# Token lists of the first two experts formed on chip in an attention and mixture-of-experts kernel

## What was changed

While the tiles run, the kernel sums, for experts 0 and 1, a table with the token of each list place: VectorE writes a one-hot matrix (place against rank) for each of the two, TensorE multiplies its four halves by a column of token numbers and one that marks a filled place, and VectorE adds the products up. After the last tile the first four gathers take their indices from this table; the last scatter follows them. The gate/up weights of both experts are loaded when the last tile's projections are done with their buffers, and are split by ScalarE and VectorE around the last tile's output projection. The zeroing of the padding moves to the start. The overflow table has its blocks across partitions, and two matmuls turn it into rows.

```diff
@@ sync
-            store_rows(Tile(T // 2 - 1, 1))
-            for q in x2_stored + xn_stored:
-                sp.wait_ge(q, CREDIT * DMA + T // 2 * DMA)
...
+            sp.wait_ge(sig["q_done"], T + CREDIT)
+            load_gu(0, raw_gu[0], gu_loaded[0])
+            sp.wait_ge(sig["k_done"], T + CREDIT)
+            load_gu(1, raw_gu[1], gu_loaded[1])
+            sp.wait_ge(sig["v_done"], T + CREDIT)
+            load_d(0, raw_d[0], d_loaded[0])
+            store_rows(Tile(T // 2 - 1, 1))
             sp.wait_ge(sig["o_done"], T + CREDIT)
-            load_gu(0, raw_gu[0], gu_loaded[0])
             load_c(0, c_loaded)
-            load_d(0, raw_d[0], d_loaded[0])
             load_cd(0, cd_loaded)
-            load_gu(1, raw_gu[1], gu_loaded[1])
             sp.wait_ge(lists_ready, 1)
-            for m in range(3):
-                load_idx(Expert(0, m))
+            load_idx(Expert(0, 2))
@@ gpsimd
-            scatter(Tile(T // 2 - 1, 1))
-            pool.wait_ge(scattered, T * (TOPK * DMA) + DMA)
-            pool.sem_inc(lists_ready, 1)
...
-            gather_rows(Expert(0, 0))
-            gather_rows(Expert(0, 1))
+            pool.wait_ge(first_ids_ready, 1)
+            for q in xn_stored:
+                pool.wait_ge(q, CREDIT * DMA + T // 2 * DMA)
+            settle(pool)
+            for e in range(2):
+                gather(xg[e][:, 0, :], first_ids[:, 2 * e:2 * e + 1]).then_inc(gathered[e], DMA)
+                gather(xg[e][0:CAP2, 1, :], first_ids[0:CAP2, 2 * e + 1:2 * e + 2]).then_inc(gathered[e], DMA)
+            scatter(Tile(T // 2 - 1, 1))
+            pool.wait_ge(scattered, T * (TOPK * DMA) + DMA)
+            pool.sem_inc(lists_ready, 1)
+            for q in x2_stored:
+                pool.wait_ge(q, CREDIT * DMA + T // 2 * DMA)
+            pool.wait_ge(added, ZEROED)
             gather_rows(Expert(0, 2))
@@ tensor
+            def first_lists(y):
+                pe.wait_ge(sig["hot2_done"], y.t + 1 + CREDIT)
+                for n in range(4):
+                    o = 3 * E + 2 * n
+                    last = nc.tensor.matmul(vl[:, o:o + 2], hot2[:, n // 2, n % 2 * P:(n % 2 + 1) * P], tokrow[:, :],
+                                            start=True, stop=True)
+                last.then_inc(sig["ids_done"], 1)
...
                 pe.wait_ge(sig["attnT_done"], t + 1 + CREDIT)
+                if mode == "loop":
+                    first_lists(z)
                 mm4(ko[:, :], attnT, wT["wo"]).then_inc(sig["o_done"], 1)
+                if mode == "last":
+                    first_lists(z)
...
             ranks(end)
+            first_lists(end)
...
+            def turn_meta():
+                pe.wait_ge(meta_part, 1)
+                for n in range(2):
+                    last = nc.tensor.matmul(vl[0:1, n * P:n * P + KMAX], meta_col[:, n:n + 1], ident[:, 0:KMAX],
+                                            start=True, stop=True)
+                last.then_inc(meta_turned, 1)
...
             turn_rows(Expert(0, 0))
+            turn_meta()
@@ scalar
             tiles(act, body)
+            for n in range(2):
+                act.wait_ge(gu_loaded[n], 2 * DMA)
+                copy(gu[n][0][:, :, :], raw_gu[n]).then_inc(early_hi, 1)
@@ vector
             cp_w("wo", 1, 3)
+            link(v.tensor_copy(tokrow[:, 0:1], tokpart[:, :]))
+            link(v.memset(tokrow[:, 1:2], -float(FAR)))
+            for n in range(2):
+                for part in range(2):
+                    for rows in (aT, aTc):
+                        last = v.tensor_copy(rows[n][part][:, :, CAP:2 * P],
+                                             chunks(zrow[:, 0:2 * (2 * P - CAP)], 2 * P - CAP))
+            last.then_inc(pads_zero, 1)
...
             def weigh(z):
                 t = z.t
+                dve.wait_ge(sig["sel_done"], t + 1 + CREDIT)
+                link(v.tensor_copy(sel2[:, :], sel[:, 0:2]))
...
                 link(v.tensor_tensor(slotb[:, :], vl[:, E:2 * E], run[:, :], ALU.add))
+                link(v.tensor_tensor(run[:, :], vl[:, 2 * E:3 * E], run[:, :], ALU.add))
+                link(v.tensor_tensor(rank2[:, :], slotb[:, 0:2], base_e[:, 0:2], ALU.subtract))
+                for e in range(2):
+                    last = v.tensor_scalar(hot2[:, e, :], place1[:, :], rank2[:, e:e + 1], sel2[:, e:e + 1],
+                                           ALU.is_equal, ALU.mult)
+                last.then_inc(sig["hot2_done"], 1)
...
+            def collect(z):
+                dve.wait_ge(sig["ids_done"], z.t + 1 + CREDIT)
+                link(v.tensor_tensor(gathered_ids[:, :, :], gathered_ids[:, :, :],
+                                     vl[:, 3 * E:3 * E + 8].rearrange("p (n two) -> p n two", two=2), ALU.add))
+                link(v.tensor_scalar_add(tokrow[:, 1:2], tokrow[:, 1:2], float(P)))
...
                 if mode != "last":
                     residual1(y)
+                if mode == "loop":
+                    collect(z)
...
             end = Tile(T // 2 - 1, 1)
+            for n in range(2):
+                dve.wait_ge(early_hi, n + 1)
+                v.tensor_tensor(gu[n][1][:, :, :], raw_gu[n], gu[n][0][:, :, :].bitcast(F32),
+                                ALU.subtract).then_inc(early_lo, 1)
+            v.memset(act_a[0:P - F2, 1, :], 0.0)
+            collect(end.ahead(-1))
             residual2(end)
...
             rows_of_lists(end)
+            collect(end)
+            v.scalar_tensor_tensor(out=first_ids[:, :], in0=gathered_ids[:, :, 0], scalar=float(FAR),
+                                   in1=gathered_ids[:, :, 1], op0=ALU.add, op1=ALU.add).then_inc(first_ids_ready, 1)
...
             gu_lo(Expert(0, 0))
+            block_table()
             rows_lo(Expert(0, 0))
+            block_rows()
```

More of the change, by code:

```diff
@@ L31 @@
 SMALL_SCALE = 0.05
-LINKS = 33
+LINKS = 37
 def most_blocks(experts, tokens, choices):
@@ L66, in perceiver_moe @@
     SPARE = 256
+    FAR = 4 * B * S
     STEP = P // 2
@@ L179, in perceiver_moe @@
         slotf = sb("slotf", [P, TOPK])
+        sel2 = sb("sel2", [P, 2])
+        place1 = sb("place1", [P, 2 * P], BF16)
+        rank2 = sb("rank2", [P, 2])
+        tokrow = sb("tokrow", [P, 2], BF16)
+        tokpart = sb("tokpart", [P, 1])
+        gathered_ids = sb("gathered_ids", [P, 4, 2])
+        first_ids = sb("first_ids", [P, 4], I32)
         slot = sb("slot", [P, 2, TOPK], I32)
@@ L186, in perceiver_moe @@
                  "ssub0_done ssub1_done sexp0_done sexp1_done sp0_done sp1_done av_done attnT_done o_done x2_done ln3_var ln3_rstd ln3_done "
-                 "logit_done lmax_done lexp_done sel_done rank_done slot_done").split()
+                 "logit_done lmax_done lexp_done sel_done rank_done slot_done hot2_done ids_done").split()
         sig = {n: sem(n) for n in names}
@@ L206, in perceiver_moe @@
         lists_empty = sem("lists_empty")
+        first_ids_ready = sem("first_ids_ready")
+        early_hi = sem("early_hi")
+        early_lo = sem("early_lo")
         probs_parts = [probs_buf[:, c * D:(c + 1) * D] for c in range(NC)]
@@ L211, in perceiver_moe @@
                    "wv": [v_sb[:, :], flat(qT), flat(attnT), flat(kT)], "wo": probs_parts}
-        stage_g = sb("stage_g", [E, D])
-        meta = sb("meta", [P, E])
+        stage = sb("stage", [P, D])
+        stage_g = stage[0:E, :]
+        hot2 = stage[:, 0:2 * P].bitcast(BF16).rearrange("p (e n) -> p e n", e=2)
         raw_gu = [flat(wT[n])[:, 0:2 * NC * FI].rearrange("p (c i) -> p c i", c=NC) for n in ("wq", "wk")]
@@ L250, in perceiver_moe @@
         pads_zero = sem("pads_zero")
-        meta_f = sb("meta_f", [1, 4, KMAX])
         meta_i = sb("meta_i", [1, 4, KMAX], I32)
         meta_half = sb("meta_half", [1, KMAX], I32)
+        meta_col = sb("meta_col", [P, 4])
+        meta_le = sb("meta_le", [P, E])
+        meta_part = sem("meta_part")
+        meta_turned = sem("meta_turned")
         sc = ctxT_buf[:, 0:E * E].rearrange("p (a b) -> p a b", b=E)
-        sc2 = ctxT_buf[:, E * E:2 * E * E].rearrange("p (a b) -> p a b", b=E)
         cnt = sb("cnt", [P, E])
@@ L262, in perceiver_moe @@
         cum = sb("cum", [P, E])
-        ordi = sb("ordi", [1, KMAX])
+        ordp = sb("ordp", [P, 1])
         lower = sb("lower", [P, E, E], BF16)
@@ L333, in __init__ @@
                 self.ring, self.round = m % 4, i + m // 4
+                self.early = isinstance(i, int) and self.e < 2
             def ahead(self, k):
@@ L544, in _ @@
                            allow_small_or_imprecise_dtypes=True).then_inc(pool_chain, 1)
-            nc.gpsimd.iota(ordi[:, :], [[1, KMAX]], base=0, channel_multiplier=0,
+            nc.gpsimd.iota(ordp[:, :], [[0, 1]], base=0, channel_multiplier=1,
+                           allow_small_or_imprecise_dtypes=True).then_inc(pool_chain, 1)
+            nc.gpsimd.iota(tokpart[:, :], [[0, 1]], base=0, channel_multiplier=1,
+                           allow_small_or_imprecise_dtypes=True).then_inc(pool_chain, 1)
```

(67 more changed lines are left out.)

## What the kernel has to compute

```python
x = x + cross_attention(layernorm(x), ctx, mask)
x = x + self_attention(layernorm(x), w_q, w_k, w_v, w_o)
h = layernorm(x)
logits = h @ gate_w.T
sel = top_k(sigmoid(logits), 4)
w = softmax(logits)[sel]; w = w / w.sum()
large = sum_e cw[e] * (silu(h @ Wg[e]) * (h @ Wu[e])) @ Wd[e]        # 32 experts, 192 wide
small = sum_c cw2[c] * (silu(h @ cWg[c]) * (h @ cWu[c])) @ cWd[c]    # 16 chunks, 128 wide, one per two experts
x = x + large + 0.05 * small
```

## The kernel as it stood

| what | value |
|---|---|
| median of 3 runs | 659.55 us (657.89 to 660.52) |
| profiled execution | 663.67 us, span 661.3 us |
| PE busy | 571.1 us, 86% of the span |
| VectorE (DVE) busy | 423.0 us, 64% |
| ScalarE (ACT) busy | 282.7 us, 43% |
| GpSimd (POOL) busy | 257.2 us, 39% |
| mean of one gate/up weight split on VectorE (L1431, gu_lo) | 1759 ns x16 |

### Profiler output for the unedited kernel

How to read it: one execution, slowest core, us unless ns; L and a number is a source line. 1 busy time by engine, 2 the same in 40 slices (tenths; PEclk the granted TensorE clock), 3 DMA queues, 4 the chain that set the end, 5 groups by cost and what they waited for, 6 DMA issues and landing times.

```text
span 661.3 us, 13930 instructions
## 1 busy us (share of the span) xinstructions
PE 571.1 (86%) x4734; PEld 488.4 (74%) x4735; DVE 423.0 (64%) x841; ACT 282.7 (43%) x464; POOL 257.2 (39%) x211
## 2 busy tenths in 40 slices
PE   4899898989898897309999999999999999899960
PEld 3587584848575765108999999999999998899850
DVE  2655848575766647485887667767878777686510
ACT  1431222323131311205676556756667666566310
POOL 5001030311203030262466656565676564754430
PEclk9999999989998999758999999999999999999985
DMA  8603030304121000537799999889999899977754
GB/s 304 232 1 114 3 116 1 114 0 113 32 81 35 13 33 1 155 86 221 202 234 228 241 265 217 215 187 253 254 234 226 214 228 268 265 195 180 161 75 146
DMA packets 95067, 101.57 MB, mean 154 GB/s; under 512 B 27853, under 2 KB 61645, under 8 KB 95008
## 3 DMA queue, kind: packets, MB, share of 16 engines
q1 hardware_dynamic: 81280, 78.36, 40.0%
q0 software_dynamic: 13760, 22.86, 19.0%
HBM read 87.75 MB, written 21.02 MB: 164 GB/s over the span
## 4 chain that ended last, share of the span: by engine, by line
PE 48%; issue 24%; DVE 9%; DMA 6%; POOL 6%; ACT 4%; SPq 1%; POOLq 0%; ACTq 0%; DVEq 0%
PE bank L950 11%; PE bank L912 10%; PE bank L924 5%; PE pair L924 5%; PE pair L912 5%; POOL list_scratch L573 3%; PE tpair L686 3%; PE bank L713 2%; PE bank L744 2%; DMA ctx_sb<-xn_scratch,idx 2%; PE tpair L886 2%; DMA x_scratch<-ctx_sb,back 1%; POOL x_scratch L611 1%; ACT gu_hi L1087 1%; DVE cgu_lo L1431 1%
## 5 line engine op out<-in xcount | busy, mean ns | idle before, releaser
L611 POOL DMA_INDIRECT x_scratch<-ctx_sb,back x64 | 127.3, 1989 | 115.4 <-DMA x_scratch<-ctx_sb,back 63.2
L523 POOL TENSOR_TENSOR rstd<-vare,neghalf 128x1 f32<-128x1 f32 x24 | 13.6, 566 | 190.5 <-DVE vare L1184 190.2
L598 POOL DMA_INDIRECT ctx_sb<-xn_scratch,idx x64 | 73.6, 1150 | 34.0 <-issue 25.8
L912 PE MATMUL bank<-xT_hi,gu_hi 128*128 128x208 f32 x256 | 72.9, 285 | 2.6 <-DVE probs_buf L1447 2.6
L912 PE MATMUL bank<-xT_hi,gu_lo 128*128 128x208 f32 x256 | 70.6, 276 | 0.0
L912 PE MATMUL bank<-xT_lo,gu_hi 128*128 128x208 f32 x256 | 70.5, 276 | 0.0
L886 PE MATMUL tpair<-ident,ctx_sb 128*128 128x128 f32 x128 | 33.2, 321 | 22.4 <-DMA ctx_sb<-xn_scratch,idx 22.4
L912 PEld LDWEIGHTS bank<-xT_hi,gu_hi 128*128 128x128 f32 x256 | 49.9, 195 | 3.3 <-DVE probs_buf L1447 2.6
L912 PEld LDWEIGHTS bank<-xT_lo,gu_hi 128*128 128x128 f32 x256 | 49.6, 194 | 0.0
L912 PEld LDWEIGHTS bank<-xT_hi,gu_lo 128*128 128x128 f32 x256 | 49.6, 194 | 0.0
L573 POOL DMA_INDIRECT list_scratch<-entry,slot x32 | 31.7, 992 | 40.6 <-DVE slot L1318 30.9
(11 more groups left out here) (228 smaller groups left out, 1581.1 us busy)
## 6 DMA issues: line engine op xcount, KB each, us to landing
wvT<-in_L_ffn_Wd_dram SPq DMA_DIRECT2D x33, 256.0 KB, 5.3
wvT<-in_L_ffn_Wd_dram SPq DMA_DIRECT2D x66, 128.0 KB, 6.1
ctx_sb<-in_ctx_dram SPq DMA_DIRECT2D x8, 1024.0 KB, 5.3
wqT<-in_L_ffn_Wg_dram SPq DMA_DIRECT2D x17, 384.0 KB, 3.5
wqT<-in_L_ffn_Wu_dram SPq DMA_DIRECT2D x17, 384.0 KB, 4.4
wkT<-in_L_ffn_Wg_dram SPq DMA_DIRECT2D x16, 384.0 KB
wkT<-in_L_ffn_Wu_dram SPq DMA_DIRECT2D x16, 384.0 KB
woT<-in_L_ffn_cWg_dram SPq DMA_DIRECT2D x17, 256.0 KB, 5.3
```

Source lines behind the costliest of these rows:

```text
L523: nc.gpsimd.tensor_tensor(rstd[:, col:col + 1], vare[:, col:col + 1], neghalf[:, :], ALU.pow).then_inc(sig[f"{n}_rstd"], 1)
L598: return nc.gpsimd.indirect_dma_start(dst, None, xn_dram, bass.IndirectOffsetOnAxis(ap=at, axis=0), bounds_check=B * S - 1, oob_is_err=False)
L611: return nc.gpsimd.indirect_dma_start(acc_dram, bass.IndirectOffsetOnAxis(ap=at, axis=0), src, None, compute_op=ALU.add)
L912: last = nc.tensor.matmul(dst, lhsT(pw, c), xT[px][:, c, x.par, :], start=(c == 0 and n == 0), stop=(c == NC - 1 and n == 2))
```

## Expected

The prediction took the join of the two stages, where TensorE does almost no work before the first expert, as the place of gain: 7.3 - 2 - 1.5, about 4 us off 659.55, gave 655.3 us, range 650 to 660.

## On the chip

New time over old: 1.0078, so slower.

| what | before | after |
|---|---|---|
| median | 661.25 us (16 runs) | 666.42 us (16 runs) |
| ratio, 95% interval | | 1.0078 (1.0052 to 1.0103) |
| profiled execution, span | 663.67 us, 661.3 us | 665.55 us, 663.6 us |
| PE busy | 571.1 us, 86% | 574.3 us, 87% |
| DVE busy | 423.0 us | 427.8 us |

The ratio is taken without one slow run of after (674.15 us). The change makes the kernel slower by about 5 us. There the two profiles differ by 4.8 us, and near 550 us by 4.7 us; that their spans differ by 2.3 us only is due to 2.4 us of late gather waits which the profiled execution of before had and that of after had not.

The account below looks back on a forecast made before the run.

Parts of the forecast that it names:

- 7.3 - 2 - 1.5: Whole kernel: 7.3 us kept at the join, less 2 us in loop tiles and 1.5 us for padding and table writes.
- The first expert's products start 8.8 us earlier: Join of the stages: the first expert's matmuls start at 292.1 us instead of 300.89 us, some 8.8 us earlier.
- 1 us was set down for the two weight splits: Before the last residual: two splits and a sum overrun 4.00 us by some 1 us, already held in the 8.8 us.
- The third expert's rows land near 303 us, so 7.3 us of the gain stay: Join of the stages: the third expert's scatter follows four gathers, rows land near 303 us, leaving 7.3 us of gain.
- Each loop tile costs 0.4 us, some 2 us in all: Six loop tiles: four small matmuls ahead of the output projection, some 0.4 us a tile, about 2.4, taken as 2 us.
- VectorE's new work fits nearly into its 0.88 us of idle time: Loop tiles: VectorE's added list work nearly fits its 0.88 us of idle time, within the 0.4 us a tile.
- The early padding costs 1.5 us at the start: Start: pad zeroing and two table writes, about 1.5 us, ahead of a context copy that had waited only 0.16 us.
- Strongest way to the other side, 1.6 us of wait in every tile, 664 us: Loop tiles: projection waits for one-hot products, 1.6 us or more each, 10 us in all, about 664 us; slower 0.09.

## Review

### Why the prediction was wrong

The prediction was 655.3 us, 4 us faster; the change measured 5.2 us slower (666.42 against 661.25 us; 666.11 against 662.00 us when it was run again). **The main cause: the tiles pay 4.0 us for the on-chip lists, and the 6.0 us by which the first expert starts earlier are lost again at the second, whose products wait 5.0 us for the third expert's rows.** From the last tile's output projection to the products that the third and fourth expert share, 63.0 us pass after the change and 62.6 us before it, so nothing of the gain reaches the steady state. Start up to the first tile's output projection +0.4, tiles +4.0, join of the stages +0.4: +4.8 us in the two profiles, beside the 5.2 and 4.1 us measured. (The prediction's own terms, 7.3 - 2 - 1.5, are 3.8 us and give 655.75 us, 0.45 us above its forecast.)

- *The first expert's products start 8.8 us earlier*: right in its mechanism, the size too large. They start 6.0 us earlier, counted from the last tile's output projection. Of the missing 2.8 us, 0.9 us stand ahead of the last ranks: VectorE reads them 18.2 us behind the last projection instead of 16.4, an increase of 1.9 us where 1 us was set down for the two weight splits, because the previous tile's scatter on GpSimd, later than before, also held up the last norm by 0.9 us. The first two gather instructions took 2.1 and 1.7 us, against 1.0 us each in the kernel before.
- *The third expert's rows land near 303 us, so 7.3 us of the gain stay*: this step failed. The prediction put 1.5 us on the third expert's longer way and did not ask what would be issued beside its gather; in the kernel before, the gathers waited for had taken 2.2 and 4.0 us. The last scatter now follows four gathers, the list is read at 301.5 us, 14.7 us later than before (4.4 us of it because the last projection starts later), and the load queue had waited for the same flag, so that the third expert's weights and rows came to the DMA engines together: the gather took 7.95 us, its rows were there at 313.7 us, and the second expert's products start 0.2 us earlier than before, no more.
- That this wait is what ate the gain is shown by taking it away: with the third expert's list formed on chip too, TensorE did not wait, and the products shared by the third and fourth expert began 58.4 us behind the last projection, 4.2 us earlier than before the change. The third list cost the tiles another 1.5 us (215.4 us, against 213.8 to 214.0 us in four profiles with two lists), so the time came only to 665.2 us beside 662.9, which its interval does not set apart from the change.
- That the weights make the gather slow is shown by moving them. With the weights held until the rows had landed, the gather took 2.9 us and the rows were there 42.7 us behind the last projection, near the 41 us that 303 us had meant; but then the weights were late and TensorE waited 3.7 us for them one step further on, 666.8 us in all. Issued before the list was ready, they slowed the last scatter from 2.1 to 6.5 us, 669.0 us in all. The Trainium skill says in "DMA: Bandwidth & Descriptors", section "Issuing engines are not separate DMA queues", that transfers of all issuing engines run on the same 16 DMA engines and interleave; the traces agree, with 7.95 us beside the sync queue's loads and 2.89 us without them for the same GpSimd gather.
- *Each loop tile costs 0.4 us, some 2 us in all*: mis-sized; the six tiles cost 4.0 us (213.9 us from the first tile's output projection to the last tile's, 209.9 us before, 209.7 us with the list work alone taken out). The four small matmuls take 0.25 us, near what was counted. What failed is the step that VectorE's new work fits nearly into its 0.88 us of idle time: that idle time was read from a tile whose readout (the eight matmuls ahead of the output projection) took 2.88 us. In three of the six loop tiles of before the readout took 1.94 us, and there VectorE had no idle time ahead of the step that takes the readout; where the readout is as fast after the change, TensorE waits 0.9 us for the one-hot matrices.
- Which tiles have that idle time goes with the granted clock. Over seven profiles (three without the list work, four with two lists) a loop tile without the list work takes 29.8 us where the clock stays at 1.00 (2.4 GHz) and 31.2 us where part of it runs at 1.2 GHz (0.93 to 0.96 on the mean of the tile); with two lists it takes 31.0 and 31.2 us. So the list work costs some 1.2 us a tile at the full clock and nothing that shows where the clock falls. One kernel without the lists had the fallen clock in all six tiles and took 212.4 us, so the cost of the six tiles lies between 1.4 and 4.3 us, by how many of them keep the full clock.
- *The early padding costs 1.5 us at the start*: 0.4 us in this profile, from the start to the first projection (0.5 to 1.0 us in five others that have the early padding, 2.6 us in one). TensorE does wait 1.2 us for the context copy, but it reached that point 0.6 us earlier in this run, and before it had waited 0.2 us there.
- *Strongest way to the other side, 1.6 us of wait in every tile, 664 us*: the direction was right, the place only in part. The tiles lost 0.7 us each, not 1.6, and the third expert's rows, which took the gain, had been put into the sum as 1.5 us.
- The rest of the change shows no gain by itself: without the on-chip lists, and with the early loads kept off the gathers, the kernel took 663.8 us beside 662.0 us (ratio 1.0020, 0.9990 to 1.0049). Without that hold it took 671.1 us, since weights split early let the next loads out on top of the first gathers: the second gather landed after 7.3 us without the hold and after 2.2 us with it.

What stays open: why the clock falls in some loop tiles and not in others. In the kernel before, TensorE had waited the same 1.7 us ahead of the readout in tiles of both kinds.

### What to carry to other kernels

A shortcut for the first items of a pipeline is worth what the next item lets through: follow the chain of the first item that still takes the long way, with its new start, before any gain is booked. A small indirect transfer takes its time from what else was just issued, so its duration may be taken from a row only if the loads around it stay where they are; here 2 to 3 us became 6.5 to 8 us. And a slack read from one tile of a loop should be read from all of them, together with the granted clock, and the smallest taken.

### What the runs showed of the hardware

A small indirect transfer issued among a batch of weight loads (1.8 MB in seven transfers: 2 x 384 KB and 2 x 256 KB for the third expert and its pair, 512 KB for the second's down weights) lands 4 to 5 us later than the same transfer without them. The second gather of an expert and the last scatter of a tile, from the instruction to the landing:

| transfer | first of the weights issued | landing |
|---|---|---|
| gather, third expert, change | 3.3 us ahead | 7.95 us |
| the same, weights held | none | 2.89 us |
| gather, first expert, no on-chip lists | 2.3 us ahead | 7.26 us |
| the same, weights held | none | 2.15 us |
| last scatter, 1 KB, weights between | 2.9 us ahead | 6.54 us |
| last scatter, change | none | 2.13 us |

A scatter of 128 pairs of 8 bytes was held up nearly as long as a gather of 80 rows of 2 KB: what the loads add, 4.4 and 5.1 us, hardly depends on the bytes moved in these two cases. Whether the small transfer waits for the loads ahead of it or takes turns with them was not measured.
